# A graph layer on one core: table pieces one operation a step, the last step and the merge reordered, semaphores cleared inside the loop

## The chip, the cores and the metric

One core of one Trainium2 chip runs the kernel. The metric is the device time of one execution in microseconds (us); less is better. Engines: PE is TensorE (PEld its weight loads), DVE is VectorE, ACT is ScalarE, POOL is GpSimd, SP is SyncE. An engine takes its instructions in the order written; engines wait for one another by semaphores. POOL issues the indirect transfers (gathers and scatters), SP the plain ones.

## The reference, cut to what matters

```python
N, E, H, D = 6250, 200000, 8, 32
h = (layernorm(x) @ W.T).reshape(N, H, D)
alpha = einsum(h[src], a_src) + einsum(h[dst], a_dst)
alpha = alpha + sum(relu(edge_attr @ edge_W.T + edge_b) * h[dst])
alpha = where(alpha >= 0, alpha, 0.2 * alpha)
ex = exp(alpha - segment_max(alpha, dst)[dst])
out = segment_sum(h[src] * ex / segment_sum(ex, dst)[dst], dst) + bias
x = x + out
x = x + mixture_of_2_experts(layernorm(x))      # with a layernorm of its own
```

The edges come sorted by `dst`, about 32 to a node.

## The kernel before, in words

A **prologue** loads the edges, sorts them into rows of four slots (all four of one destination node) and writes per-node rows (`scr["rows"]`) and the tables of the first group of blocks to memory. A block is 128 rows; there are 440 blocks, 4 to a step, so 110 **steps** in `edge_loop`, written out without a loop instruction. 128 blocks (32 steps) make a group; the tables of group i+1 are made on DVE, a piece at the end of each step of group i, by `expand(i, u)` with u the number of the step in its group (three groups are made so, since the first is made in the prologue).

In a step q, for each of its blocks b:
- POOL (`gather`, line 1044) issues four indirect transfers, each 128 node rows into `src_in`. It waits for the block of two steps ago to be read (`weighted`) and for the near copy of the block before (`near`).
- SP loads attributes, windows, places and flags of step q+2 and stores the sums of step q-1 (line 954).
- PE: `front` (line 1091 `p_enc`, line 1098 `p_pick`), `add_up` (line 1119, eight records a block, the weighted sum into `p_sum`), and once a step `turn_rows` (line 1103, after DVE's `row_top`) and `turn_back` (line 1108).
- ACT: copies `near` (line 1241) and `sums` (line 1262), makes `hot` and the exponentials `p_turn` (line 1249).
- DVE: `front` (lines 1319, 1323), `scores` (lines 1331 to 1339, ending in `row_top`), `scan` (lines 1346, 1351), `fall` (line 1357), `weigh` (line 1369, the values times the weights, four a step). Blocks 2 and 3 of a step are weighed in the step after.

The **pieces of the table**: at u = 0 to 15 `move_words` and `move_attrs` by turns; at u = 16 `make_rows_of` (lines 175 to 198); at u = 17 a cast of 128x1536 values to bf16 and a subtraction of it (lines 207, 209); at u = 18 a second cast and subtraction and a third cast (lines 207, 209, 211); at u = 19 to 23 (`TURNED_AT`) five turned copies (line 1514, from a PE transpose, line 1128). SP stores the tables after its step u = 22 (`STORED_AT`) and they are read from u = 28 on (`LOADED_AT`).

**The end.** Neighbouring blocks can share a node; a *merge* adds up the pieces at block ends (880 items in 7 tiles). Order before:
- DVE `last` (line 1580): step 108, `place_gains` (lines 1455 to 1460), step 109, `chain_tops` (lines 1470 to 1480), `scale_parts` (line 1488; `scale_part`, lines 1484 and 1486, seven tiles, all after one wait for all seven gathered tiles; then `over`, line 1502).
- PE `last` (line 1195): step 108, `count_blocks` (line 1159, then a wait for `place_gains`, then line 1164), step 109 in the loop's own order (`add_up` of blocks 2 and 3 of step 108 inside it), `merge_items` (lines 1172, 1175, 1182, 1185).
- SP `last` (line 988): stores of steps 107 to 109, each one transfer, a wait for their landing, then 56 `sem_clear` (line 1000) of the prologue's semaphores.
- POOL `last` (line 1048): six gathers of early items (line 1058), a wait for all stores, the seventh (line 1063), then seven scatters (line 1070), each waiting for ACT's `whole` (line 1300). Then the block ends: all engines meet, and the **epilogue** begins with POOL at line 1716.

`make_items` (lines 1552 to 1578) runs on DVE after step 98; SP stores the items after step 99 (`ITEMS_AT`) and loads them after step 101.

Of the kernel before, what the change touches and what calls it, by code (L numbers as in the profile page):

```python
# [200 lines left out]
def part_attrs(nc, x, i, attrs, parts):  # L201


    of = parts[:, EF * i:EF * (i + 1), :]
    x.wait()
    if i < 2:
        x.link(nc.vector.tensor_copy(of, attrs))
        x.wait()
        x.link(nc.vector.tensor_tensor(attrs, attrs, of, ALU.subtract))
    else:  # L210
        x.link(nc.vector.tensor_copy(of, attrs))


def prologue(nc, a, scr, keep):

    with Scope(nc) as m:
# [363 lines left out]
        def _(dve):  # L580
# [165 lines left out]
            for i in range(3):  # L746
                part_attrs(nc, x, i, planes[:, 1:, :], parts)
# [46 lines left out]
TURNED_AT = 2 * WAY_BITS + 3  # L794
# [8 lines left out]
def edge_loop(nc, a, scr, keep):  # L803

    with Scope(nc) as m:
# [58 lines left out]
        def over_rows(rows, n):  # L864
# [15 lines left out]
        item_parts, together, parts_in = keep["parts"], keep["together"], keep["pool_dma"]["parts"]  # L880
# [17 lines left out]
            fall scale scaled_up scales made chained whole last_up over put""".split()  # L898
# [23 lines left out]
        def _(sp):  # L922
# [65 lines left out]
            def last():  # L988
# [5 lines left out]
                for k in (STEPS - 2, STEPS - 1):  # L994
                    store(straight(k))
                for one in s_stored:
                    sp.wait_ge(one, 16 * STEPS // RING)

                for one in keep["spent"]:
                    nc.sync.sem_clear(one)  # L1000
# [9 lines left out]
            for k in range(RING):  # L1010
                body(straight(k))
            for i in range(GROUPS - 1):
                for u in range(turn):
                    if u == LOADED_AT:
                        sp.wait_ge(s["table_stored"], 48 * (i + 1))
                    body(straight(RING + i * turn + u))
                    if u == STORED_AT:
                        store_group(i, P)
            for k in range(RING + (GROUPS - 1) * turn, STEPS - 2):
# [8 lines left out]
        def _(pool):  # L1028
# [19 lines left out]
            def last():  # L1048
# [29 lines left out]
        def _(pe):  # L1078
# [75 lines left out]
            def count_blocks():  # L1154
# [5 lines left out]
                up.then_inc(s["gains_up"], 1)  # L1160
# [960 lines left out]
```

## Time and profile before

| what | value |
|---|---|
| runs | 2942.6 us median of 3 (2940.24 to 2943.18) |
| the profiled execution | 2941.56 us, of which the span is 2939.8 us |
| busy share of the span | PE 76%, DVE 77%, POOL 63%, ACT 35% |
| granted TensorE clock, mean of the span | 0.859 |
| steps 0 to 109, first to last `row_top` | 189.0 to 2429.8 us |
| epilogue, first instruction | 2482.16 us |

A row of the timeline reads: start, duration, engine, line, operation, output <- inputs, count, and in brackets how long the engine sat idle before it and what ended that. "issue" as a releaser means that the profile shows no wait. In the page's part 5 a group shows its busy time and mean duration, then the idle time just before its instructions.

### The profile page before, as it was taken

To read this page: it belongs to the slowest core of one execution; us is meant where nothing else is said; L and a number is where in the kernel's file an instruction comes from. 1 tells how busy PE (TensorE), PEld (TensorE's weight loads), DVE (VectorE), ACT (ScalarE), POOL (GpSimd) and SP (SyncE) were. 2 spreads that over 40 slices of the span, in tenths; PEclk is the share of its full clock that TensorE was granted. 3 is DMA by queue.
4 is the path that set the end of the run, shared out by engine and by line. 5 is a ranking of instruction groups with operands and counts; after the bars stand their busy time and mean duration, and the time that the engine had idled before them with its cause. 6 is when DMAs were issued, how large, how long until landed. Compare 5 with 4: busy or idle time off the path is not lost. (4 is left out here: it accounts for less than half of the span.)

```text
span 2939.8 us, 35382 instructions
## 1 busy us (share of the span) xinstructions
PE 2226.7 (76%) x8570; PEld 1478.2 (50%) x8570; DVE 2276.7 (77%) x3634; ACT 1028.9 (35%) x2823; POOL 1866.4 (63%) x1993
## 2 busy tenths in 40 slices
PE   0857777787777777777777787777777774689998
PEld 0524545454454444454454454445444442168887
DVE  7858898988888999888888989888888883813224
ACT  2723333333333333333333333333333331533332
POOL 2267777777777777777777777777777773462000
PEclk9968788878879888789888888888888887789999
DMA  9456666657666666656666666566666652210000
GB/s 268 171 163 185 175 187 178 185 160 217 183 181 192 181 182 188 173 173 206 192 185 180 191 178 184 168 184 207 181 191 171 198 164 63 70 33 14 18 22 34
DMA packets 236703, 468.62 MB, mean 159 GB/s; under 512 B 53417, under 2 KB 144250, under 8 KB 236270
## 3 DMA queue, kind: packets, MB, share of 16 engines
q0 software_dynamic: 90000, 262.14, 32.7%
q1 hardware_dynamic: 145678, 204.28, 21.6%
q8 instruction: 59, 0.97, 0.1%
q14 instruction: 118, 0.97, 0.1%
q10 hardware_dynamic: 848, 0.26, 0.0%
HBM read 379.04 MB, written 87.41 MB: 159 GB/s over the span
## 5 line engine op out<-in xcount | busy, mean ns | idle before, releaser
L1044 POOL DMA_INDIRECT src_in<-t_node_rows,row_src x1760 | 1690.0, 960 | 570.3 <-issue 492.9
L1119 PE MATMUL p_sum<-weighted,hot 128*128 128x264 f32 x3520 | 1097.7, 466 | 365.1 <-issue 241.0
L1119 PEld LDWEIGHTS p_sum<-weighted,hot 128*128 128x128 f32 x3520 | 771.2, 228 | 676.7 <-issue 356.5
L1319 DVE SCALAR_TENSOR_TENSOR prod<-p_enc,near 128x512 f32<-128x512 f32 x880 | 561.4, 678 | 79.4 <-ACT near L1241 76.2
L1369 DVE TENSOR_TENSOR weighted<-src_in,p_turn 128x1024 f32<-128x1024 f32 x440 | 533.9, 1214 | 100.7 <-PE p_turn L1108 65.3
L1323 DVE TENSOR_REDUCE dots<-prod 128x32 f32<-128x1024 f32 x440 | 536.9, 1220 | 15.2
L1262 ACT COPY sums<-p_sum 128x264 f32<-128x264 f32 x440 | 165.1, 375 | 729.3 <-PE p_sum L1119 725.0
L1241 ACT COPY near<-p_pick 128x272 f32<-128x272 f32 x440 | 170.5, 387 | 559.7 <-PE p_pick L1098 559.7
L1098 PE MATMUL p_pick<-win,hotT 128*128 128x272 f32 x880 | 362.4, 498 | 0.6 <-issue 0.6
L1091 PE MATMUL p_enc<-expander,attrT 30*128 30x256 bf16 x1760 | 308.1, 300 | 5.4 <-DMA attrT<-t_block_attr 5.4
L1091 PEld LDWEIGHTS p_enc<-expander,attrT 30*128 30x128 bf16 x1760 | 174.3, 121 | 119.9 <-issue 79.2
L1098 PEld LDWEIGHTS p_pick<-win,hotT 128*128 128x128 f32 x880 | 146.3, 209 | 103.2 <-issue 101.5
L1981 DVE TENSOR_TENSOR acc<-acc,p_y 128x256 f32 (+1 forms) x49 | 20.6, 421 | 206.3 <-PE p_y L1793 201.3
L1783 PE MATMUL p_up<-x2T,w 128*128 (+2 forms) x800 | 175.3, 378 | 6.4 <-DMA b<-in_L_ffn_b 6.4
L1219 ACT ACTIVATE apart<-node_at,row_near 128x128 f32<-128x128 f32 x440 | 177.0, 402 | 0.0
L1793 PE MATMUL p_y<-w,act_h 128*128 128x256 f32 x784 | 173.2, 379 | 0.0
L1783 PEld LDWEIGHTS p_up<-x2T,w 128*128 128x128 f32 x800 | 150.9, 192 | 26.9 <-DMA b<-in_L_ffn_b 6.5
L1793 PEld LDWEIGHTS p_y<-w,act_h 128*128 128x128 f32 x784 | 148.9, 190 | 20.2
L1858 ACT ACTIVATE act_h<-p_up,b 128x256 f32<-128x256 f32 (+1 forms) x200 | 92.1, 470 | 158.3 <-PE p_up L1783 157.3
L1103 PE MATMUL p_turn<-ident,row_top 128*32 128x128 f32 x110 | 32.8, 298 | 144.8 <-DVE row_top L1339 144.8
L1223 ACT ACTIVATE hot<-apart 128x128 f32<-128x128 f32 x440 | 137.1, 311 | 13.9
L1331 DVE TENSOR_TENSOR raw<-dots,src_in 128x128 f32<-128x128 f32 x110 | 32.3, 294 | 98.2 <-DMA src_in<-t_node_rows,row_src 97.3
(356 smaller groups left out, 1582.7 us busy)
## 6 DMA issues: line engine op xcount, KB each, us to landing
win<-t_node_rows SPq DMA_DIRECT2D x440, 136.0 KB, 3.1
t_block_sums<-sums SPq DMA_DIRECT2D x110, 528.0 KB, 3.6
hotT<-t_block_places SPq DMA_DIRECT2D x110, 256.0 KB, 4.3
src_in<-t_node_rows,row_src POOLq DMA_INDIRECT x1760, 2.8
attrT<-t_block_attr SPq DMA_DIRECT2D x330, 36.0 KB
t_node_rows<-out_rows SPq DMA_DIRECT2D x49, 136.0 KB, 1.7
x<-in_x SPq DMA_DIRECT2D x4, 1536.0 KB, 27.0
out_x<-x SPq DMA_DIRECT2D x48, 128.0 KB
```

Source lines behind the costliest of these rows:

```text
L1044: pool.indirect_dma_start(src[:, q.par, b, k, :], None, scr["rows"], bass.IndirectOffsetOnAxis(ap=row_src[:, group % 2, k, at_block:at_blo ...
L1091: last = nc.tensor.matmul(p_enc[(PAIRS * b + half) % len(p_enc)][:, j, :], slots, keep["expander"][:, :], start=True, stop=True)
L1098: nc.tensor.matmul(p_near, hotT[:, q.par, b, :], win[:, q.par, b, :], start=True, stop=True).then_inc(s["picked"], 1)
L1119: last = nc.tensor.matmul(p_sum[b % 2][:, 0:ROW], hot[:, q.par, b, :], weighted[:, b, k, :], start=(k == 0), stop=(k == W - 1))
L1219: nc.scalar.activation(apart[:, :], keep["node_at"][:, :], ACT.Abs, bias=row_near[:, group % 2, at_block:at_block + 1]).then_inc(s["apart" ...
L1241: nc.scalar.copy(near[:, q.par, b, :], p_near).then_inc(s["near"], 1)
L1262: nc.scalar.copy(sums[:, q.par, b, :], p_sum[b % 2][:, 0:ROW]).then_inc(s["sums"], 1)
L1319: nc.vector.scalar_tensor_tensor(prod[:, 2 * half:2 * half + 2, :], p_enc[(PAIRS * b + half) % len(p_enc)][:, :, :], 0.0, near[:, q.par, b ...
L1323: nc.vector.tensor_reduce(dots[:, q.par, b, :, :].rearrange("p k h -> p (k h)"), prod[:, :, :].rearrange("p k (h d) -> p (k h) d", h=H), A ...
L1369: nc.vector.tensor_tensor(heads(weighted[:, b, :, 0:D]), heads(src[:, q.par, b, :, 0:D]), spread(p_weight[:, b, :, :], HD), ALU.mult).then ...
L1783: last = nc.tensor.matmul(p_up[n % 4][:, 0:cols], w1[:, k, i, f * P:(f + 1) * P], x, start=(i == 0), stop=(i == 1))
L1793: last = nc.tensor.matmul(p_y[u][:, :], act_h[:, b, n, u * P:(u + 1) * P], w2[:, k, f, :], start=(n == 0), stop=(n == TOPK * hidden - 1))
```

## The change

`part_attrs` is split in two functions, `round_attrs` (a cast) and `leave_attrs` (a subtraction), and u = 17 to 21 take one of them each; the turned copies move to u = 22 to 26. `make_items` is cut in two, run after steps 98 and 99, and SP's transfers of the items move one step later. The clears of semaphores move from SP's end into the steps, one a step. In the end the order of DVE and PE changes, the last store is cut in two with a semaphore of its own, and so is the wait for the seventh gather.

```diff
-TURNED_AT = 2 * WAY_BITS + 3
+TURNED_AT = 2 * WAY_BITS + 6
...
@@ SP, last()
-                for k in (STEPS - 2, STEPS - 1):
-                    store(straight(k))
+                store(straight(STEPS - 2))
+                q = straight(STEPS - 1)
+                for b0, b1 in ((0, Q - 1), (Q - 1, Q)):
+                    sp.wait_ge(s["sums"], Q * q.s + b1)
+                    sp.dma_start(rows[q.s, :, b0 * ROW:b1 * ROW], sums[:, q.par, b0:b1, :].rearrange("p q e -> p (q e)")).then_inc(s["last_stored"], 16)
...
-                for one in keep["spent"]:
-                    nc.sync.sem_clear(one)
...
@@ SP, the steps
                     body(straight(RING + i * turn + u))
+                    if spent:
+                        nc.sync.sem_clear(spent.pop())
...
-                if k == ITEMS_AT:
+                if k == ITEMS_AT + 1:
                     items_out()
-                if k == ITEMS_AT + 2:
+                if k == ITEMS_AT + 3:
                     items_in()
...
@@ POOL, last()
                 for one in s_stored:
-                    pool.wait_ge(one, 16 * STEPS // RING)
+                    pool.wait_ge(one, 16 * (STEPS // RING - (1 if one is s_stored[q.par] else 0)))
+                pool.wait_ge(s["last_stored"], 32)
...
-                                        bass.IndirectOffsetOnAxis(ap=keep["item_of"][0:last_n, t:t + 1], axis=0)).then_inc(parts_in, 16)
-                pool.wait_ge(parts_in, 16 * ITILES)
+                                        bass.IndirectOffsetOnAxis(ap=keep["item_of"][0:last_n, t:t + 1], axis=0)).then_inc(last_part_in, 16)
+                pool.wait_ge(parts_in, 16 * (ITILES - 1))
+                pool.wait_ge(last_part_in, 16)
...
@@ PE, count_blocks()
+            def add_gains():
+
                 pe.wait_ge(s["hots"], GROUPS)
                 for g in range(GROUPS):
...
@@ PE, merge_items(), after the transposes of the scales
+                add_gains()
                 for t in range(ITILES - 1):
                     pe.wait_ge(s["made"], t + 1)
...
-                    if t == 1:
+                    if t == 2:
                         pe.wait_ge(s["past"], 2)
...
-                    if t == 3:
+                    if t == 4:
                         pe.wait_ge(s["at_made"], 1)
...
@@ PE, last()
                 body(straight(STEPS - 2), 1)
                 count_blocks()
-                body(straight(STEPS - 1), 0)
-                for b in range(2, Q):
-                    add_up(straight(STEPS - 1), b)
+                q = straight(STEPS - 1)
+                add_up(q.prev(), 2)
+                pe.wait_ge(s["row_top"], q.s + 1)
+                turn_rows(q)
+                add_up(q.prev(), 3)
+                turn_back(q)
+                for b in range(Q):
+                    add_up(q, b)
                 merge_items()
...
@@ DVE, scale_parts()
+                dve.wait_ge(s["scaled_up"], ITILES)
...
+                dve.wait_ge(parts_in, 16 * (ITILES - 1))
+                for t in range(ITILES - 1):
+                    scale_part(t)
+                dve.wait_ge(last_part_in, 16)
+                scale_part(ITILES - 1)
+                dve.wait_ge(s["last_up"], 1)
+                nc.vector.tensor_copy(over, p_over).then_inc(s["over"], 1)
                 dve.wait_ge(s["past_up"], 1)
                 nc.vector.tensor_copy(sum_row, p_past[:, 0:P]).then_inc(s["past"], 1)
...
@@ DVE, expand()
-                elif k == 2 * WAY_BITS + 1:
-                    part_attrs(nc, x, 0, attrs, parts)
-                elif k == 2 * WAY_BITS + 2:
-                    part_attrs(nc, x, 1, attrs, parts)
-                    part_attrs(nc, x, 2, attrs, parts)
+                elif k <= 2 * WAY_BITS + 5:
+                    part, left = divmod(k - 2 * WAY_BITS - 1, 2)
+                    (leave_attrs if left else round_attrs)(nc, x, part, attrs, parts)
...
@@ DVE, last()
                 body(straight(STEPS - 2))
+                q = straight(STEPS - 1)
+                for b in range(2, Q):
+                    weigh(q.prev(), b)
+                scores(q)
+                scan(q)
+                fall(q)
+                for b in range(Q):
+                    weigh(q, b)
+                chain_tops()
                 place_gains()
-                body(straight(STEPS - 1), False)
-                for b in range(2, Q):
-                    weigh(straight(STEPS - 1), b)
-                chain_tops()
                 scale_parts()
...
@@ DVE, the steps
                         add_bias(tile)
+                    begin_items()
+                if k == RING + (GROUPS - 1) * turn + 1:
                     make_items()
```

## Rows read from the trace of the kernel before

**Rows 1.** The page's part 5: POOL's gathers in all the steps.
```profile
L1044 POOL DMA_INDIRECT src_in<-t_node_rows,row_src x1760 | 1690.0, 960 | 570.3 <-issue 492.9
```

**Rows 2.** Line 1044 by itself, in three stretches: count, ns min/median/max, first and last start.
```profile
L1044 POOL DMA_INDIRECT src_in<-t_node_rows,row_src x64: 943/949/2484, 599.7 to 683.7; - x64
...
L1044 POOL DMA_INDIRECT src_in<-t_node_rows,row_src x64: 943/949/2481, 1910.5 to 1993.7; - x64
...
L1044 POOL DMA_INDIRECT src_in<-t_node_rows,row_src x241: 945/949/1425, 885.6 to 1189.3; - x121
```

**Rows 3.** Timeline of POOL, steps u = 17 to 19 of the first group.
```profile
602.16 1.59 POOL L1044 DMA_INDIRECT src_in<-t_node_rows,row_src  x1 [0.30 <-DVE weighted L1369]
604.06 1.49 POOL L1044 DMA_INDIRECT src_in<-t_node_rows,row_src  x1 [0.30 <-issue]
...
623.90 2.48 POOL L1044 DMA_INDIRECT src_in<-t_node_rows,row_src  x1 [0.30 <-issue]
...
638.94 0.94 POOL L1044 DMA_INDIRECT src_in<-t_node_rows,row_src  x1 [1.29 <-ACT near L1241]
```

**Rows 4.** Timeline of DVE, ends of steps u = 17 and u = 18 of the first group.
```profile
601.98 0.95 DVE L207 CAST l_parts<-kept_planes 128x1536 bf16<-128x1536 f32 x1
...
623.51 1.76 DVE L209 TENSOR_TENSOR kept_planes<-kept_planes,l_parts 128x1536 f32<-128x1536 f32 x1
625.31 0.96 DVE L211 CAST l_parts<-kept_planes 128x1536 bf16<-128x1536 f32 x1
```

**Rows 5.** Busy time by stretch: step u = 19; length, PE, PEld, DVE, ACT, POOL, PEclk, DMA, GB/s.
```profile
627.50:648.60 21.10, 18.67 (x59) 11.60 (x59) 17.23 (x25) 6.80 (x21) 15.24 (x17) 0.69 0.55 159
```

**Rows 6.** Timeline of POOL, after SP has sent the items out.
```profile
2248.79 0.95 POOL L1044 DMA_INDIRECT src_in<-t_node_rows,row_src  x1 [2.42 <-DVE weighted L1369]
```

**Rows 7.** SP: line 1000 by itself, and SP's waits of the whole span (total, times, longest).
```profile
L1000 SPq EVENT_SEMAPHORE_RANGE_CLEAR  x56: 25/30/49, 2452.1 to 2455.8; - x56
...
SPq L954 <- ACT sums L1262: 913.5, 110, 20.3
...
SPq L805 <- PEq L805: 26.3, 1, 26.3
```

**Rows 8.** Timeline of DVE, from the end of step 108 through the merge.
```profile
2426.94 0.16 DVE L1455 COPY l_parts<-p_pick 128x4 f32<-128x4 f32 x1 [2.50 <-PE p_pick L1159]
...
2428.86 0.28 DVE L1331 TENSOR_TENSOR raw<-dots,src_in 128x128 f32<-128x128 f32 x1
...
2440.27 4.62 DVE L1369 TENSOR_TENSOR weighted<-src_in,p_turn 128x1024 f32<-128x1024 f32 x4 [2.33 <-ACT p_turn L1249]
...
2444.80 0.92 DVE L1470 SCALAR_TENSOR_TENSOR l_parts<-kept_planes,l_parts 8x440 f32<-8x440 f32 x1
...
2450.42 1.06 DVE L1480 TENSOR_TENSOR l_parts<-l_parts,src_in 8x880 f32<-8x880 f32 x1
...
2456.32 0.43 DVE L1484 TENSOR_TENSOR kept_planes<-kept_planes,src_in 128x256 f32<-128x256 f32 x1 [2.86 <-DMA kept_planes<-t_block_sums,item_of_in]
```

**Rows 9.** Busy time by stretch, as in rows 5: the middle of what rows 8 show.
```profile
2428.86:2440.27 11.41, 8.15 (x26) 5.51 (x26) 4.60 (x10) 1.39 (x6) 1.10 (x1) 0.70 0.09 26
```

**Rows 10.** Timeline of PE, the stretch of rows 8.
```profile
2428.99 2.11 PE L1164 MATMUL p_pick<-l_words_turned,l_parts 128*50 128x128 f32 x8 [2.09 <-DVE l_words_turned L1460]
...
2432.78 3.52 PE L1119 MATMUL p_sum<-weighted,hot 128*128 128x264 f32 x8 [1.36 <-issue]
...
2441.59 7.36 PE L1119 MATMUL p_sum<-weighted,hot 128*128 128x264 f32 x32 [1.74 <-DVE weighted L1369]
...
2456.88 4.23 PE L1175 MATMUL p_enc<-kept_planes 128*6 128x264 f32 x12 [3.74 <-DVE kept_planes L1486]
```

**Rows 11.** Timeline of POOL, the same stretch and the start of the epilogue.
```profile
2452.81 0.93 POOL L1063 DMA_INDIRECT kept_planes<-t_block_sums,item_of_in  x1 [22.85 <-DMA t_block_sums<-sums]
...
2463.02 1.03 POOL L1070 DMA_INDIRECT t_block_sums<-src_in,chain_to  x1 [9.27 <-ACT src_in L1300]
...
2482.16 0.54 POOL L1716 MEMSET acc<- 128x528 f32 x1 [10.45 <-POOLq L805]
```

More of the change, by code:

```diff
@@ L198, in make_rows_of, with part_of, round_attrs, leave_attrs @@
     x.link(nc.vector.tensor_scalar(flags[:, 1:P], new[:, 1:P], -BIG, None, ALU.mult))
-def part_attrs(nc, x, i, attrs, parts):
-    of = parts[:, EF * i:EF * (i + 1), :]
+def part_of(parts, i):
+    return parts[:, EF * i:EF * (i + 1), :]
+def round_attrs(nc, x, i, attrs, parts):
     x.wait()
[L206 to L211, printed above, removed]
+    x.link(nc.vector.tensor_copy(part_of(parts, i), attrs))
+def leave_attrs(nc, x, i, attrs, parts):
+    x.wait()
+    x.link(nc.vector.tensor_tensor(attrs, attrs, part_of(parts, i), ALU.subtract))
 def prologue(nc, a, scr, keep):
@@ L879, in edge_loop @@
         over = over_rows(ITILES - 1, ROW)
-        item_parts, together, parts_in = keep["parts"], keep["together"], keep["pool_dma"]["parts"]
+        item_parts, together = keep["parts"], keep["together"]
+        parts_in, last_part_in = keep["pool_dma"]["parts"], keep["pool_dma"]["last_part"]
         p_scales = p_enc[0][:, 0, 0:ITILES * H].rearrange("p (t h) -> p t h", h=H)
@@ L897, in edge_loop @@
             tops_in gains_up gains hots past_up past carry at_made at_up sum_at twice chain_run chain_tops
-            fall scale scaled_up scales made chained whole last_up over put""".split()
+            fall scale scaled_up scales made chained whole last_up over put last_stored""".split()
         s = {n: m.sem("l_" + n) for n in names}
@@ L993, in last @@
                                  keep["tops"][q * H:(q + 1) * H, :, :].rearrange("h n e -> h (n e)")).then_inc(s["tops_in"], 16)
-                for k in (STEPS - 2, STEPS - 1):
-                    store(straight(k))
+                store(straight(STEPS - 2))
+                q = straight(STEPS - 1)
+                rows = scr["sums"][0:BLOCKS * P, :].rearrange("(n p q) e -> n p (q e)", q=Q, p=P)
+                for b0, b1 in ((0, Q - 1), (Q - 1, Q)):
+                    sp.wait_ge(s["sums"], Q * q.s + b1)
+                    sp.dma_start(rows[q.s, :, b0 * ROW:b1 * ROW], sums[:, q.par, b0:b1, :].rearrange("p q e -> p (q e)")).then_inc(s["last_stored"], 16)
                 for one in s_stored:
-                    sp.wait_ge(one, 16 * STEPS // RING)
-                for one in keep["spent"]:
-                    nc.sync.sem_clear(one)
+                    sp.wait_ge(one, 16 * (STEPS // RING - (1 if one is s_stored[q.par] else 0)))
+                sp.wait_ge(s["last_stored"], 32)
             for k in range(RING):
@@ L1564, in make_items @@
                 nc.vector.tensor_copy(item_i[:, :, 0], sum_row_at[:, :]).then_inc(s["items_made"], 1)
+            def make_items():
+                y.wait()
                 y.link(nc.vector.tensor_tensor(last_new[:, :], item[:, :, 1], item[:, :, 0], ALU.not_equal))
@@ L2063, in build @@
     with Scope(nc) as m:
-        pool_dma = {n: m.sem("s_pool_" + n) for n in ("enc_loaded", "enc_moved", "subs", *(f"runs{g}" for g in range(GROUPS)), "parts")}
+        pool_dma = {n: m.sem("s_pool_" + n) for n in ("enc_loaded", "enc_moved", "subs", *(f"runs{g}" for g in range(GROUPS)), "parts", "last_part")}
         acc_loaded = [m.sem(f"s_acc_loaded{g}") for g in range(5)]
```

31 lines of the change are left out of this document (15 added, 16 removed).

## The prediction

> **What bounds the kernel now.** I read the page's costliest groups first, then line 1044 by itself, then the timelines of the engines where its rhythm breaks, then the merge. In the steps the longest queue is POOL's gathers: 1690.0 us busy and 570.3 idle over 1760 of them [rows 1], so (1690.0 + 570.3) / 110 = 20.5 us a step, nearly the whole step. The reader is to see that most of the idle time is the 0.30 us which stands before every gather [rows 3] with nothing to wait for: a gather costs 0.949 + 0.30 = 1.25 us, 16 of them 20.0 us a step. POOL is the bound of the steps; another engine costs time only where it makes POOL late. Where the table's last pieces are made, 64 gathers take 683.7 - 599.7 = 84.0 us from first to last start in the first group and 83.2 in the third [rows 2] (the second lies between), against 63 x 1.25 = 78.8. So about 5.2 + 5.0 + 4.4 = 14.6 us are lost in the three groups. That is all that the split could give back.
>
> The loss has two kinds. Three gathers are longer than 0.95, by 0.64, 0.54 and 1.53 [rows 3], exactly while DVE casts and subtracts [rows 4]: the one at 623.90 ends at 626.38, when the last cast ends (626.27). That is 2.7 us of held gathers. The rest, some 2 us, is waiting for others, as the 0.99 over the usual 0.30 at 638.94 [rows 3]: DVE comes late out of u = 18, PE stands still, its granted clock is 0.69 on average in the next step [rows 5], a mean of the levels 2.4 and 1.2 GHz, and `near` comes late.
>
> After the steps nothing covers anything: from the end of step 108 to the epilogue, 2424.4 (2426.94 less 2.50 idle [rows 8]) to 2482.16 [rows 11], is one chain of waits.
>
> **The change part by part.** *The split.* DVE's work is unchanged: three casts of 0.95 and two subtractions of 1.76 a group [rows 4]. What changes is how much lies between two `row_top`s: 2.7 and 3.7 us in two steps become 0.95 to 1.76 in five. I take the waits away, 2 us a group, and leave 0.5 for new small ones. The held gathers stay, since each operation still holds POOL once: three casts by 0.64 and two subtractions by 0.54 [rows 3] make 3.0. The loss is then 3.5 us a group, 10.5 in all: **4.1 us less**. Bounds: at best the five steps lose as little as those at u = 0 to 15, where DVE has short pieces: 303.7 us over 240 gathers [rows 2], 1.265 each, 1.0 us lost in 63, a gain of 14.6 - 3.0 = 11.6. At worst each subtraction holds POOL 1.53 as at 623.90 and one wait of 1.0 stays: 1.9 + 3.1 + 1.0 = 6.0 a group, 3.4 us slower. I take the value from the casts' own rows, since they are the same operations.
>
> *The turned copies* move three steps later, past SP's store of the tables. They are needed only for u = 30, and the pieces have left the steps they go to: 0, at worst one wait of 1.0 a group. *Items.* After SP's small transfers of the items POOL waited 2.42 [rows 6]; they go out one step later, into the same traffic, with `make_items` halved: 0, bounds 2.1 either way. *Clears.* 56 take 3.7 us [rows 7], and SP waits 26.3 at the block's end after them, so the end gains nothing. In a step one is 0.07 us on a queue that waits 913.5 / 110 = 8.3 us a step for `sums`: 0, without that cover 3.7 in all.
>
> *The last step.* Now, after 2424.44, DVE waits 2.50 for PE, places gains until 2428.86, and only then begins step 109; the four `weigh`s start at 2440.27 [rows 8]. In the new order two `weigh`s come first (4.62 / 4 = 1.16 each), so `scores` starts at 2426.8, its gathers landed by then. From there to 2440.27 now passes 11.41 us, of which DVE works 4.60 [rows 9], 2.3 without two `weigh`s, and waits 6.8. In that wait PE runs `add_up` of block 2, 3.52 us at the low level, ahead of turning back, and later that of block 3 [rows 10]. In the new order the first of them runs beside `scores`; the wait left is, as an estimate from these rows, 6.8 - 3.5 = 3.3. So the `weigh`s start at 2426.8 + 2.3 + 3.3 = 2432.4, **7.9 earlier**.
>
> *The merge.* `weigh`s until 2437.0; `chain_tops` 6.7 (2444.80 to 2451.48 [rows 8]) until 2443.7, its table loaded since SP sends it as soon as `scan` is done; `place_gains`, 1.9 (2426.94 to 2428.86), until 2445.6. Here the change adds a wait: PE holds the `p_enc` products of the six tiles back until the gains are placed and line 1164 has run: 2.11, then 4.23 for the products [rows 10], until 2451.9. Now they end at 2456.88 + 4.23 = 2461.1. Behind PE's new wait stand the products, then DVE's `over`, ACT's `whole` and POOL's scatters, so it is on the path. The other branch is shorter: PE's `add_up`s 2433.7 to 2441.1, and from their end to the seventh tile on DVE 7.4 (2448.95 to 2456.32 [rows 8, 10]), at 2448.5; cutting the store and the wait in two therefore matters little, except that six tiles no longer wait for the seventh. Scatters start 1.9 after the products (2463.02 [rows 11]), and from there to 2482.16 nothing changes. So **9.2 us less**. Bounds: with line 1164 and the products in half the time 3.2 more, 12.4. With all six `add_up`s at 3.52 the `weigh`s start some 3.4 later, the `add_up`s end at 2451.2, and POOL has the seventh tile at 2458.6; scatters at 2459, a gain of 4.
>
> *Sum.* 4.1 + 9.2 = 13.3. The profiled execution took 2941.56 (span 2939.8), 1.0 under the median of the runs shown, 2942.6. 2941.6 - 13.3 = 2928.3; on the median's scale **2929 us**.
>
> **The rivals.** (a) *PE at the low level through the last step.* For it: its clock is 0.70 in that stretch now [rows 9]. Against: PE stands still less in the new order. The merge gives 4 instead of 9.2: 2934. (b) *Only casts hold POOL.* The gather at 604.06 [rows 3] would be long for another reason; the five operations hold 1.9 a group, the loss is 2.4, the gain 7.4: 2926. Against: that gather starts 1.1 us after the cast has ended, while the subtraction runs. The Trainium skill, page "SBUF — State Buffer", section "Who interferes with whom", states this rule: casts in a two-port mode shut GpSimd out, while `tensor_tensor` meets only its reads, not descriptor writing, which it marks as inferred. By that rule the time is 2926; the row at 604.06 speaks against it. (c) *The split gives nothing*, since five operations alone meet POOL more often than five in a row: loss as now or up to 3.4 more, 2933 to 2937. (d) *Slower: PE sinks to the low level in all five split steps.* Place: u = 17 to 21. The step at 627.50 took 21.10 with the clock at 0.69 [rows 5]; with a mean piece of (3 x 0.95 + 2 x 1.76) / 5 = 1.3 it is 22.4, 2.4 over POOL's 20.0, 12 a group where 4.9 is lost now: 21 more, less 9.2: 2954. It decides from 8 us lost a group on. Against it: at u = 0 to 15 pieces of this size cost 0.25 us a step [rows 2].
>
> **How the numbers follow.** The forecast has 0.66, (a) 0.12, (b) 0.08, (c) 0.10, (d) 0.04. The range 2921 to 2938 takes in (a), (b), most of (c) and the bounds but for their far ends together. 0.2% is 5.9 us, about what a measurement can tell here; under 2936.7 lie the forecast, (a) and (b) nearly whole and most of (c). Faster 0.88, same 0.09, slower 0.03.
>
> **What would show it.** Right: line 1044 over the same 64 gathers takes 81 to 83 us; the cast and subtraction rows still have gathers of 1.3 to 2 us beside them; no wait of `near` near 1.3 at u = 19; the four `weigh`s start about 15.8 - 7.9 = 8 us after the end of step 108's DVE work, the first scatter about 29.5 after it (now 38.6), the clears stand in the steps. Wrong: the 64 gathers still at 84 (the split is worth nothing); `add_up`s at 3.5 in the last step (a); scatters that start right after the seventh gather has landed rather than after the products (then the store is the path); an epilogue that does not shift with the scatters.

## The result, and the profile after

| what | before | after |
|---|---|---|
| 20 runs each, median (lowest to highest) | 2940.52 us (2933.91 to 2946.97) | 2926.19 us (2922.03 to 2936.51) |
| ratio, 95% interval | | 0.9954, 0.9947 to 0.9961 |
| the profiled execution (its span) | 2941.56 (2939.8) | 2928.69 (2926.9) |
| granted TensorE clock, mean of the span | 0.859 | 0.858 |

The change takes 14.3 us off, 11.5 to 15.6 by the interval (0.39 to 0.53% of 2940.5). The forecast was 13.3 us and 2929. Single executions of one kernel lie up to 10 us from their median, so terms of 1 to 5 us are read from traces here, several of one code side by side.

In the lines of the new kernel, the gathers of line 1044 are now at 1058, `weigh` at 1395, the cast at 209, the subtraction at 215, the placing of the gains at 1481 to 1486, `add_up` at 1136, the products before `over` at 1196, the scatters at 1087, the first instruction of the epilogue at 1754. Steps are counted s = 0 to 109, so piece u of the first group is made at the end of step s = u + 2. **T0** is the end of DVE's weighing of block 1 of step 108: 2424.44 before, 2420.16 after (2418.95 + 1.21).

**The pieces.** The same 64 gathers of each group as in [rows 2], line 1058 by itself (count, ns min/median/max, first and last start):

```profile
L1058 POOL DMA_INDIRECT src_in<-t_node_rows,row_src x64: 942/946/1993, 598.2 to 679.9; - x64
...
L1058 POOL DMA_INDIRECT src_in<-t_node_rows,row_src x64: 942/946/2299, 1253.6 to 1335.1; - x64
...
L1058 POOL DMA_INDIRECT src_in<-t_node_rows,row_src x64: 942/946/2002, 1909.0 to 1990.6; - x64
```

81.7, 81.5 and 81.6 us where it was 84.0, 83.9 and 83.2: inside the 81 to 83 of the forecast. (The third cast now comes behind the 64th gather, so what it costs is not in these numbers.) The gathers at the casts and subtractions, from POOL's timeline of the first group:

```profile
586.59 0.94 POOL L1058 DMA_INDIRECT src_in<-t_node_rows,row_src  x1 [1.91 <-DVE weighted L1395]
593.17 0.94 POOL L1058 DMA_INDIRECT src_in<-t_node_rows,row_src  x1 [1.89 <-ACT near L1267]
600.67 1.61 POOL L1058 DMA_INDIRECT src_in<-t_node_rows,row_src  x1 [0.30 <-DVE weighted L1395]
...
621.34 1.98 POOL L1058 DMA_INDIRECT src_in<-t_node_rows,row_src  x1 [0.30 <-issue]
...
641.13 1.13 POOL L1058 DMA_INDIRECT src_in<-t_node_rows,row_src  x1 [0.30 <-issue]
...
658.83 0.95 POOL L1058 DMA_INDIRECT src_in<-t_node_rows,row_src  x1 [0.30 <-issue]
660.08 1.99 POOL L1058 DMA_INDIRECT src_in<-t_node_rows,row_src  x1 [0.30 <-issue]
```

and DVE's timeline beside it:

```profile
600.51 0.95 DVE L209 CAST l_parts<-kept_planes 128x1536 bf16<-128x1536 f32 x1
...
620.75 1.75 DVE L215 TENSOR_TENSOR kept_planes<-kept_planes,l_parts 128x1536 f32<-128x1536 f32 x1
641.20 0.95 DVE L209 CAST l_parts<-kept_planes 128x1536 bf16<-128x1536 f32 x1
659.50 1.75 DVE L215 TENSOR_TENSOR kept_planes<-kept_planes,l_parts 128x1536 f32<-128x1536 f32 x1
```

Each operation now stands alone, and each still makes one gather long: by 0.66 and 0.18 at the casts (by 0.58 at the third, 682.14, not shown), by 1.03 and 1.04 at the subtractions. The gather of 621.34 ends at 623.32, 0.82 after the subtraction's end (622.50); the one of 660.08 ends at 662.07, 0.82 after 661.25. The wait for `near` of 1.29 in u = 19 [rows 3] is gone. The two waits of 1.9 at the top stand ahead of the five pieces; they will matter below.

**The end.** Timeline of DVE from step 108 on, to be read beside [rows 8]:

```profile
2418.95 3.47 DVE L1395 TENSOR_TENSOR weighted<-src_in,p_turn 128x1024 f32<-128x1024 f32 x3
...
2427.33 4.61 DVE L1395 TENSOR_TENSOR weighted<-src_in,p_turn 128x1024 f32<-128x1024 f32 x4 [0.35 <-ACT p_turn L1275]
2431.86 0.92 DVE L1496 SCALAR_TENSOR_TENSOR l_parts<-kept_planes,l_parts 8x440 f32<-8x440 f32 x1
...
2438.47 0.14 DVE L1481 COPY l_parts<-p_pick 128x4 f32<-128x4 f32 x1
...
2440.30 0.19 DVE L1517 COPY src_in<-p_enc 128x48 f32<-128x48 f32 x1
```

Timeline of PE, beside [rows 10]:

```profile
2422.54 2.05 PE L1136 MATMUL p_sum<-weighted,hot 128*128 128x264 f32 x8
...
2424.54 1.95 PE L1136 MATMUL p_sum<-weighted,hot 128*128 128x264 f32 x8
...
2439.57 0.59 PE L1192 MATMUL p_enc<-ident,src_in 8*128 8x8 f32 x7 [3.55 <-ACT src_in L1323]
2440.44 1.45 PE L1184 MATMUL p_pick<-l_words_turned,l_parts 128*50 128x128 f32 x8 [0.28 <-DVE l_words_turned L1486]
2441.82 4.20 PE L1196 MATMUL p_enc<-kept_planes 128*6 128x264 f32 x12
```

Timeline of POOL, beside [rows 11]:

```profile
2438.98 0.97 POOL L1079 DMA_INDIRECT kept_planes<-t_block_sums,item_of_in  x1 [13.79 <-DMA t_block_sums<-sums]
2447.93 1.02 POOL L1087 DMA_INDIRECT t_block_sums<-src_in,chain_to  x1 [7.97 <-ACT src_in L1326]
...
2455.29 0.97 POOL L1087 DMA_INDIRECT t_block_sums<-src_in,chain_to  x1 [1.23 <-ACT src_in L1326]
2457.59 0.94 POOL L1087 DMA_INDIRECT t_block_sums<-src_in,chain_to  x1 [1.33 <-ACT src_in L1326]
2468.96 0.54 POOL L1754 MEMSET acc<- 128x528 f32 x1 [10.43 <-POOLq L811]
```

| after T0, us | before | forecast | after |
|---|---|---|---|
| the four `weigh`s of step 109 | 15.83 | 8.0 | 7.17 |
| the first scatter | 38.58 | 29.4 | 27.77 |
| the epilogue | 57.72 | 48.5 | 48.80 |

The reader should see two things. PE's `add_up`s of blocks 2 and 3 of step 108 take 2.05 and 1.95 beside DVE's `scores` and `scan`; before, the first of them took 3.52 [rows 10]. And the lead of the first scatter, 10.8 us, has shrunk to 8.9 at the epilogue: scatters 6 and 7 wait 1.23 and 1.33 instead of 0.30. Busy time by stretch, from the first scatter to the epilogue (length, PE, PEld, DVE, ACT, POOL, PEclk, DMA, GB/s), with step 109 up to the `weigh`s ahead of it:

```profile
2420.16:2427.33 7.17, 6.40 (x30) 4.87 (x30) 4.58 (x9) 2.48 (x9) 3.81 (x5) 1.00 0.34 102
...
2447.93:2468.96 21.03, 8.97 (x23) 3.76 (x22) 0.49 (x2) 2.13 (x6) 6.82 (x8) 0.58 0.12 44
```

The granted clock is 1.00 (2.4 GHz throughout) in the last step, where it was 0.70 [rows 9], and 0.58 in the scatters' stretch, a mean with 1.2 GHz (0.50) for most of it: PE's products for the last tiles run at the low level, and POOL waits for ACT's copies of them. The clock's own records put the low level at two places here, from 21.1 to 24.5 us after T0, in the six tiles' products (4.20), and from 31.3 on.

### The profile page after: what moved, and what is told of

Its sections match the earlier page's. It is cut to its first block and busy times, and to the rows that moved or that the text cites. A ratio compares the mean times of both kernels' runs of the same rounds, so it can differ in the third digit from the quotient of the medians.

```text
span 2926.9 us, 35385 instructions
## 1 busy us (share of the span) xinstructions
PE 2238.2 (76%) x8570; PEld 1492.7 (51%) x8570; DVE 2273.0 (78%) x3634; ACT 1025.6 (35%) x2823; POOL 1860.7 (64%) x1993
## 5 line engine op out<-in xcount | busy, mean ns | idle before, releaser
L1136 PEld LDWEIGHTS p_sum<-weighted,hot 128*128 128x128 f32 x3520 | 782.2, 231 | 676.6 <-issue 363.4
L1120 PE MATMUL p_turn<-ident,row_top 128*32 128x128 f32 x110 | 31.8, 289 | 124.1 <-DVE row_top L1365 124.0
L1275 ACT ACTIVATE p_turn<-below 128x128 f32<-128x128 f32 x110 | 30.9, 281 | 201.2 <-PE p_sum L1136 200.6
```

The costliest lines, as they stand in the source:

```text
L1136: last = nc.tensor.matmul(p_sum[b % 2][:, 0:ROW], hot[:, q.par, b, :], weighted[:, b, k, :], start=(k == 0), stop=(k == W - 1))
```

## The experiments

Ratios are to the kernel before on the same chip, with a 95% interval. In the traces I compare two stretches of each group: **A** runs from the first gather of s = 18 (u = 16) to that of s = 24 (u = 22), **B** from there to the first gather of s = 34 (the next group's u = 0); the same for s = 50 and s = 82. A and B together cover every step in which something of the pieces could pay or cost. The border between them does not keep the pieces apart: with the split the third cast of a group holds a gather of B.

**1. The split alone**

```diff
-TURNED_AT = 2 * WAY_BITS + 3
+TURNED_AT = 2 * WAY_BITS + 6
...
+                    part, left = divmod(k - 2 * WAY_BITS - 1, 2)
+                    (leave_attrs if left else round_attrs)(nc, x, part, attrs, parts)
```

Expected: 

> The kernel before with the split alone (part functions, turned copies three steps later). Theory of the prediction: the split is worth 4.1 us, 1.4 a group, and what a group gains stays: about 0.14% less than before, and against the trace of before the first gather of each step is ahead by 1.4 more after each of the three groups. Rival, from the trace of the changed kernel (steps u = 19 to 21 gain 2.5 to 3 us of lead in every group, and the lead of the first two is gone again by u = 15 of the next group): POOL is not alone the bound of the steps, a lead runs into the other engines and melts; only the last group's gain, 2.5 to 3 us, reaches the end, about 0.09% less. Rival of no gain: the same time as before.

Measured: 2937.46 us, ratio 0.9985 (0.9976 to 0.9995), 4.4 us less. Every later trace of a kernel with the split adds to it; the table that settles it stands after experiment 7.

**2. The new order of the end alone**

```diff
-                for k in (STEPS - 2, STEPS - 1):
-                    store(straight(k))
+                store(straight(STEPS - 2))
...
+                for b0, b1 in ((0, Q - 1), (Q - 1, Q)):
...
-                place_gains()
-                body(straight(STEPS - 1), False)
...
                 chain_tops()
+                place_gains()
                 scale_parts()
...
```

Expected: 

> The kernel before with the new order of the last step and of the merge alone; the clears stay at SP's end, the pieces of the table and the items as before. Theory: all of the second term of the sum is here: from the end of DVE's work on step 108 to the epilogue's first instruction 48.8 us as in the changed kernel (57.7 before), 8.9 less, 0.30% less in all; the steps before are as before. Rival: the clears, 3.7 us on SP behind the last store, stood in the way once the end is shorter: then 52 us or so and 0.18%.

Measured: 2931.45 us, ratio 0.9963 (0.9950 to 0.9977), 10.9 us less; in the trace T0 to epilogue is 49.55. The clears behind SP's last store cost nothing: 49.55 with them, against 48.80 in the trace of after and 49.5 in three later traces without. So the first theory holds, with the 8 to 9 us in the trace inside the interval of the times (6.8 to 14.7).

**3. The clears and the items alone**

```diff
+                    if spent:
+                        nc.sync.sem_clear(spent.pop())
...
-                for one in keep["spent"]:
-                    nc.sync.sem_clear(one)
...
+                    begin_items()
+                if k == RING + (GROUPS - 1) * turn + 1:
                     make_items()
```

Expected: 

> The kernel before with the clears moved into the steps and the items cut and moved a step, nothing else. Theory of the prediction: 0, the time of before within 0.05%. Rival, since the gathers of the changed kernel are 1.6 us ahead by step 17, where nothing but the clears differs: 1.5 us less (0.05%), by the same steps. Second rival: the items' move is worth up to 2.1, seen as a shorter wait of POOL after the items went out (2.42 before).

Measured: 2939.94 us, ratio 0.9995 (0.9985 to 1.0005): no difference that can be told. POOL's wait of 2.42 after the items [rows 6] stands in this trace too (at 2270.65). The lead of 1.6 us by step 17, on which the rival rested, is there in the trace of experiment 2 as well (3.6, of which 2.2 at the very first gather), whose steps are the old ones: it is scatter between executions, and the trace of before was late in those steps.

**4. The rows of the table cut over three steps too**

```diff
-                elif k == 2 * WAY_BITS:
+                elif k <= 2 * WAY_BITS + 2:
...
-TURNED_AT = 2 * WAY_BITS + 6
+TURNED_AT = 2 * WAY_BITS + 8
```

Expected: 

> The changed kernel with the rows of the table, still 4.8 us of DVE in one step (u = 16), cut over three steps as well (u = 16 to 18); pieces and turned copies go two steps later, the store of the tables with them. Theory: the 3.3 to 3.5 us that POOL still waits or is held in the gathers of step s = 20 come from this step; cut in three it leaves about 1 us, 2.4 us a group less: 7 us if a lead stays (0.25% under the changed kernel), 2.4 us if only the last group's lead reaches the end (0.08%). Rival: the same time, since more lone operations hold more gathers.

Measured: 2926.59 us, ratio 0.9954 (0.9939 to 0.9970), the changed kernel's own. Yet the trace shows what was aimed at: A takes 122.4 instead of 126.5, and the waits in s = 20 and 21, 2.8 to 3.3 us a group in the trace of after, are 0.15 to 0.36. So the two waits of 1.9 did come from the 4.6 us of `make_rows_of` in one step (576.04 to 580.63 in after). B gives it back: 204.6 instead of 202.7, and with two more traces of this code (experiment 9) 206.5 on average. Of these 3.7 more, 1.3 are held gathers, since the pieces come two steps later and meet theirs in B, and 2.5 are one wait a group. POOL's timeline of the second of the two traces, where it is longest (1.55, 2.05 and 0.92 in this experiment's own), the first gather of each later group:

```profile
822.79 0.94 POOL L1061 DMA_INDIRECT src_in<-t_node_rows,row_src  x1 [3.96 <-DVE row_near L1547]
...
1478.26 0.98 POOL L1061 DMA_INDIRECT src_in<-t_node_rows,row_src  x1 [4.17 <-DVE row_near L1547]
...
2133.53 0.94 POOL L1061 DMA_INDIRECT src_in<-t_node_rows,row_src  x1 [4.26 <-DVE row_near L1547]
```

The last turned copy, now at u = 28, comes too late for the gather that needs it, and costs what the cut saves in A. Turning as in the changed kernel, at u = 22 to 26 beside the pieces, was not run.

**5. The turned copies late, nothing else** (the kernel before, one profile)

```diff
-TURNED_AT = 2 * WAY_BITS + 3
+TURNED_AT = 2 * WAY_BITS + 6
```

Expected: 

> The kernel before with the five turned copies of a group three steps later (u = 22 to 26) and nothing else. Theory of the prediction: 0; gathers of s = 18 to 23 take 128 to 130 us and of s = 24 to 33 200.5 to 202 as before. Rival: the later place costs up to 1.0 a group, seen in s = 24 to 33 as 202.5 like in the changed kernel; or it frees s = 21 to 23 of them, where the held gathers are.

Measured: 2937.13 us; A 129.2 and B 201.3 on average, as before. The turned copies at u = 22 to 26 cost nothing, as forecast, and relieve nothing.

**6. The subtractions left out**

```diff
-                    (leave_attrs if left else round_attrs)(nc, x, part, attrs, parts)
+                    if left:
+                        x.n += 1
+                        nc.vector.memset(last_new[:, 2:3], 0.0).then_inc(x.sem, 1)
+                    else:
+                        round_attrs(nc, x, part, attrs, parts)
```

Expected: 

> The changed kernel without the six subtractions in the steps (u = 18 and u = 20 of each group; the second and third part of the attributes are then casts of the unreduced values, so this part of the computation is left out). Theory of the prediction: a lone subtraction holds POOL's gather, by 0.6 to 1.35 us in the changed kernel's trace: those long gathers vanish at u = 18 and u = 20, the casts' long gathers (0.2 to 0.65 over 0.95) stay, and the gathers of s = 18 to 23 take about 124.4 instead of 126.4 us. Rival, the rule that such an operation does not meet the writing of descriptors: gathers are as long as with them, at other work's hands.

Measured: 2924.73 us, ratio 0.9947 (0.9932 to 0.9961), with 0.9958 (0.9945 to 0.9971) for the changed kernel beside it. POOL's timeline where the first subtraction of the first group would stand:

```profile
599.32 1.67 POOL L1058 DMA_INDIRECT src_in<-t_node_rows,row_src  x1 [0.30 <-issue]
...
620.03 0.95 POOL L1058 DMA_INDIRECT src_in<-t_node_rows,row_src  x1 [0.30 <-DVE weighted L1395]
621.28 0.95 POOL L1058 DMA_INDIRECT src_in<-t_node_rows,row_src  x1 [0.30 <-issue]
622.54 0.94 POOL L1058 DMA_INDIRECT src_in<-t_node_rows,row_src  x1 [0.30 <-issue]
...
640.03 1.64 POOL L1058 DMA_INDIRECT src_in<-t_node_rows,row_src  x1 [0.30 <-DVE weighted L1395]
```

The long gathers beside the casts stay (599.32, 640.03), those of the subtractions are gone: at 621.28 and, not shown, from 658.58 to 661.08 all take 0.95. So a subtraction alone does hold POOL. The Trainium skill, page "SBUF — State Buffer", section "Who interferes with whom", has it that `tensor_tensor` with two SBUF inputs meets GpSimd's reads but not the writing of descriptors, and marks that as inferred. Rival (b) took this to leave the gathers alone; the trace disagrees with that, by 1.03 and 1.04 us in the rows above. But only a gather that begins while a subtraction runs is held. One already under way is not: that of 658.83 takes 0.95 although a subtraction starts at 659.50, while a cast that starts at 641.20 does hold the gather of 641.13. A hold at a gather's first read would look like this; no run here shows when POOL reads.

In the traces the time hardly follows. All 256 gathers of s = 18 to 33 and their like in the other groups, by line (busy us, mean ns, idle before and what ended it); first the changed kernel, then this one:

```profile
L1058 POOL DMA_INDIRECT src_in<-t_node_rows,row_src x256 | 246.2, 962 | 83.8 <-issue 71.1 <-DVE weighted L1395 7.4 <-ACT near L1267 5.3
...
L1058 POOL DMA_INDIRECT src_in<-t_node_rows,row_src x256 | 246.4, 962 | 83.3 <-issue 74.0 <-DVE weighted L1395 5.6 <-ACT near L1267 3.7
...
L1058 POOL DMA_INDIRECT src_in<-t_node_rows,row_src x256 | 246.2, 962 | 81.7 <-issue 72.0 <-DVE weighted L1395 5.0 <-ACT near L1267 4.8
```

```profile
L1058 POOL DMA_INDIRECT src_in<-t_node_rows,row_src x256 | 245.5, 959 | 83.6 <-issue 72.6 <-DVE weighted L1395 7.1 <-ACT near L1267 3.9
...
L1058 POOL DMA_INDIRECT src_in<-t_node_rows,row_src x256 | 244.6, 956 | 84.7 <-issue 72.7 <-DVE weighted L1395 8.9 <-ACT near L1267 3.1
...
L1058 POOL DMA_INDIRECT src_in<-t_node_rows,row_src x256 | 244.7, 956 | 83.7 <-issue 72.9 <-DVE weighted L1395 7.1 <-ACT near L1267 3.7
```

Busy falls by 1.3 a group (246.3 to 244.9 on average), idle grows by 1.1 (82.9 to 84.0), mostly waits for `weighted`. POOL, no longer held, waits for the others instead. But three groups of one trace are few, and in the runs' times this kernel is 3.2 us ahead of the changed one by the ratios, near the 3.8 that three groups of 1.3 would give, with intervals that overlap. Whether a hold of POOL is worth its length stays open.

**7. The changed kernel again**

Expected: 

> The changed kernel once more, unaltered, for a second trace of the same code beside the other runs. Theory (the sum of the parts measured alone, 4.4 + 10.9 + 1.5, or in the traces 1.9 a group and 8.3 to 8.9 at the end): the lead over the kernel before is again 13 to 16 us, and single losses of 1 to 3 us fall in other steps than in the first trace. Rival: a part of the gain depends on chance places in the steps; then 10 us or 18.

Measured: 2926.57 us, ratio 0.9958 (0.9945 to 0.9971), 12.4 us less by the ratio; T0 to epilogue 49.46. The single losses do move: this trace has waits of 1.91, 1.90 and 1.88 in s = 102 to 104, the first had one of 1.33 in s = 102.

With all traces, the stretches of a group on average in us, with the standard error:

| steps | traces, groups | A | B | A + B |
|---|---|---|---|---|
| as before (before, 2, 3, 5) | 4, 12 | 129.1 | 201.7 | 330.8 ± 0.3 |
| split (after, 1, 7, 8, 9 b, 10) | 6, 18 | 126.5 | 202.7 | 329.3 ± 0.3 |
| split, no subtractions (6) | 1, 3 | 125.5 | 203.5 | 328.9 ± 0.2 |
| split and rows cut (4, 9 a, 9 c) | 3, 9 | 122.6 | 206.5 | 329.0 ± 0.8 |

The split takes 2.5 us off A and pays 1.0 back in B: net 1.5 ± 0.4 a group, 4.6 in three. The same gathers taken apart, in us a group: *held* is what a gather takes over 0.95, *waits* what the idle time before it is over 0.30.

| steps | A: held, waits | B: held, waits | both |
|---|---|---|---|
| as before | 3.9, 5.4 | 0.3, 1.8 | 11.4 |
| split | 2.9, 4.0 | 1.2, 2.1 | 10.3 |
| split, no subtractions | 2.3, 3.6 | 0.6, 3.6 | 10.1 |
| split and rows cut | 1.4, 1.6 | 2.6, 4.6 | 10.2 |

So what B pays back is mostly held time that has moved there with the third cast and, in some groups, the second subtraction: 0.9 of 1.0. What the split saves is waiting, 1.3 in A of which 0.3 returns in B, 1.1 ± 0.4 in all. Most of the rest, some 0.4 of the 1.5, is not the split's: the median gather takes 0.949 in three of the four traces of the first row, 0.946 in five of the six of the second, and 0.003 over 256 gathers are 0.8 us (see the last section). Among traces with 0.949 the split is worth 2.1 a group (experiment 1 against before, 2 and 3), among those with 0.946 it is worth 1.1 (the other five against experiment 5).

**8. The gains placed first again** (the rest of DVE's order, and PE's, new)

```diff
                 body(straight(STEPS - 2))
+                place_gains()
                 q = straight(STEPS - 1)
...
                 chain_tops()
-                place_gains()
                 scale_parts()
```

Expected: 

> The changed kernel with the placing of the gains back ahead of step 109 on DVE; PE's order stays new. Theory: it costs 2.4 of waiting for PE's turned counts and 1.9 of work, 4.3 in all, and at the end it gives nothing back, since there it stands beside ACT's exponential of the scales: from the end of step 108 to the epilogue 53 instead of 48.8. Rival: DVE's wait is covered, because PE's add_ups of step 108 hold the exponentials of step 109 in any order: 49 to 50, and the gain of the end came from PE's order.

Measured: 2930.35 us, ratio 0.9965 (0.9953 to 0.9976); T0 to epilogue 52.26, 2.8 over experiment 7. DVE's timeline (T0 is 2414.48 + 1.21 = 2415.69):

```profile
2414.48 1.21 DVE L1395 TENSOR_TENSOR weighted<-src_in,p_turn 128x1024 f32<-128x1024 f32 x1
2418.18 0.16 DVE L1481 COPY l_parts<-p_pick 128x4 f32<-128x4 f32 x1 [2.49 <-PE p_pick L1176]
...
2426.65 2.35 DVE L1395 TENSOR_TENSOR weighted<-src_in,p_turn 128x1024 f32<-128x1024 f32 x2 [0.35 <-ACT p_turn L1275]
```

The wait of 2.49 is back and the `weigh`s start at T0 + 10.96, 3.8 later; 1.0 of that is regained at the end, so the placing there costs about 1 us. The theory (53) is right within 0.8; the gain of the end did not all come from PE's order.

**9. PE kept busy at the end, with and without the rows cut**

```diff
                 for b in range(Q):
                     add_up(q, b)
+                pe.wait_ge(s["sums"], Q * STEPS - 1)
+                for k in range(7):
+                    nc.tensor.matmul(p_sum[0][:, 0:ROW], hot[:, q.par, 3, :], weighted[:, 3, k % W, :], start=(k == 0), stop=(k == 6))
                 merge_items()
```

Expected of (a), with the rows cut: 

> The changed kernel with the rows cut over three steps, and in the end seven matmuls more whose result nobody reads, in PE's idle stretch between the last add_up and the turning of the scales. Theory: PE's granted clock falls to the low level in the merge because PE stood still there; kept busy it stays at the high level through the products, the six tiles' products take 2.1 to 2.8 instead of 4.20, scatters 6 and 7 follow by 1.28 instead of 2.2 and 2.3, and from the end of step 108 to the epilogue it is 45.5 to 47 instead of 48.8 to 49.5. Rival: the clock falls all the same (the two levels take turns whatever PE does), and the end takes 48.8 to 49.7. For the rows cut: 4 us less in the steps than the changed kernel, as the stretches of gathers u = 16 to 31 show (326.9 against 329.0 a group).

Expected of (b), without: 

> The changed kernel and only the seven matmuls that keep PE busy at the end, without the rows cut. Theory: from T0 to the epilogue 45.8 as in the run that had both, 3 to 3.6 us less than the changed kernel (0.10 to 0.12%); the steps as in the changed kernel. Rival: the last run's high level was chance; 48.8 to 49.5.

Expected of (c), as (a) once more: 

> Rows cut over three steps and PE kept busy, once more, beside the run with PE kept busy alone. Theory: the rows cut is worth 0.9 us a group net in the traces so far (what it gains at u = 16 to 21 it mostly loses by u = 31), so this is 1 to 4 us faster than the run with PE kept busy alone. Rival: no difference, since what POOL is spared comes back as waits, as with the subtractions left out.

Measured: (a) 2922.69 us, ratio 0.9937 (0.9923 to 0.9950); (b) 2926.10, 0.9955 (0.9942 to 0.9968); (c) 2927.09, 0.9957 (0.9940 to 0.9973). T0 to epilogue 45.85, 45.93 and 45.68: 3.5 less than the 49.4 that the five traces with the new end take on average, three times. PE's timeline of (a):

```profile
2433.24 3.28 PE L1231 MATMUL p_sum<-weighted,hot 128*128 128x264 f32 x14
2436.96 0.59 PE L1195 MATMUL p_enc<-ident,src_in 8*128 8x8 f32 x7 [0.44 <-ACT src_in L1329]
...
2438.96 2.85 PE L1199 MATMUL p_enc<-kept_planes 128*6 128x264 f32 x12
```

its POOL's:

```profile
2450.16 0.97 POOL L1090 DMA_INDIRECT t_block_sums<-src_in,chain_to  x1 [0.30 <-issue]
2452.02 0.94 POOL L1090 DMA_INDIRECT t_block_sums<-src_in,chain_to  x1 [0.89 <-ACT src_in L1332]
2463.40 0.54 POOL L1761 MEMSET acc<- 128x528 f32 x1 [10.44 <-POOLq L814]
```

and its busy time by stretch, columns as above:

```profile
2436.50:2449.00 12.50, 11.78 (x54) 5.91 (x53) 5.96 (x28) 2.30 (x6) 5.00 (x6) 1.00 0.12 42
2449.00:2454.00 5.00, 2.33 (x5) 0.85 (x4) 0.00 (x0) 0.76 (x2) 2.77 (x3) 0.50 0.30 104
```

PE no longer stands still for 3.55 us ahead of the scales, the granted clock stays at its high level through the products (2.85 instead of 4.20), scatter 6 follows without a wait, and only scatter 7 still waits (0.89). So the first low level in the merge did come from PE's idleness: it lies 18 to 25 us after T0 in every trace with the new end and idle PE, and in none of these three. The second did not: the clock falls 31.4 to 31.8 after T0 here, 31.3 to 31.9 there, and scatters 6 and 7 wait less because more of PE's products are done by then. The Trainium skill, page "TensorE: Matmul & The Clock Gate", section "Part 1: The HAM clock gate (the "warmup" mystery)", says that the clock is set by how busy PE has lately been; these traces agree for the first low level, and leave the second, which comes while PE works, without a cause.

In the runs' times the 3.5 us cannot be told: 0.9937, 0.9955 and 0.9957 against 0.9954 and 0.9958 for the changed kernel, intervals overlapping. Nor does (c) beat (b): the rows cut is worth nothing as it was made. No version here is clearly faster than the changed kernel by its time.

**10. PE's order of step 109 as before** (DVE's new)

```diff
-                add_up(q.prev(), 2)
-                pe.wait_ge(s["row_top"], q.s + 1)
-                turn_rows(q)
-                add_up(q.prev(), 3)
-                turn_back(q)
-                for b in range(Q):
-                    add_up(q, b)
+                body(q, 0)
+                for b in range(2, Q):
+                    add_up(q, b)
```

Expected: 

> The changed kernel with PE's order of step 109 as before: turning ahead of the add_ups of step 108, DVE's order stays new. Theory: ACT writes the exponentials of a step only after all add_ups of the step before; with turning first, add_up 2 starts 1.4 later and the second add_up ends 1.5 to 2 later, so the four weighs start about T0 + 8.5 instead of 7.17 (T0 is the end of the first block pair's weighing of step 108) at the high level of the clock, and from T0 to the epilogue it is 50 to 51. With PE at the low level 53. Rival: PE's order is worth nothing beside DVE's, 48.8 to 49.5 as in the changed kernel.

Measured: 2930.14 us, ratio 0.9957 (0.9942 to 0.9972); T0 to epilogue 50.32, 0.9 over experiment 7. DVE's `weigh`s:

```profile
2432.31 2.35 DVE L1391 TENSOR_TENSOR weighted<-src_in,p_turn 128x1024 f32<-128x1024 f32 x2 [2.06 <-ACT p_turn L1271]
```

They start at T0 + 8.27 (T0 is 2424.04 here) after 2.06 of waiting for ACT's exponentials, which in turn wait for the second `add_up` of step 108. In this run PE was at the high level there. Undone alone, the placing of the gains costs 2.8 and PE's order 0.9; the whole old end costs 8.8 (58.2 in four traces against 49.4 in five). The 5 us between belong to neither alone: they come of the two together or of what neither run undid (DVE's `weigh`s of step 108 ahead of `scores`, PE's new place for line 1164's work, the store and the wait cut in two). No run tells these apart. In all four old ends the clock drops to the low level 4.6 to 7.5 after T0, in step 109; in neither of these two does it before T0 + 21. That the missing 5 us are PE at the low level ahead of the exponentials fits the 3.52 of its `add_up` [rows 10], but no run held the clock with the old end: argued, not shown.

## Why the prediction was right, point by point

- **What bounds the kernel.** "POOL is the bound of the steps; another engine costs time only where it makes POOL late" fits the traces: with held time and waits taken off, A + B is 319.4 us in the first row of the tables and 318.9 to 319.0 in the others, so what a group gains or loses is what POOL is held and waits, but for the length of its own gathers. That a freed POOL may only wait elsewhere (with the subtractions gone, 1.3 of busy time became 1.1 of idle) rests on three groups of one trace.
- **The split, 4.1 forecast, 4.6 ± 1.3 by the traces, 4.4 by the times.** The held gathers stay, as forecast: 4.2 us a group before, 4.1 with the split. The waits fall from 7.2 to 6.1 over the same gathers, by 1.1 where the forecast took 1.5: in its own 64 gathers they vanish (about 2.0, 1.9 and 1.2 before, none after, where it left 0.5), and some come back later in the group. With the waits alone it would be 3.2 in three groups; most of the other 1.4 is the gathers' own length, which the forecast does not have. That the sum came so near is in part luck. So it is within the held time: the forecast counts three held gathers a group before, 2.7 us, and overlooks a fourth, so it is 3.0:

```profile
622.32 1.28 POOL L1044 DMA_INDIRECT src_in<-t_node_rows,row_src  x1 [0.31 <-issue]
```

  And for the split it prices a cast at 0.64 and a subtraction at 0.54, where the six traces have 0.39 and 0.90 on average: 3.0 in sum both ways, by two errors that cancel.
- **Which operation holds POOL.** Casts and subtractions both, as read from the gather of 604.06 [rows 3] against the rule of rival (b). Rival (b) falls by its mechanism: the subtractions do hold. Its time of 2926 was met, for other reasons.
- **Turned copies, items, clears at 0.** All three held (experiments 5 and 3; the clears also by experiment 2).
- **The last step.** `weigh`s 8.7 earlier where 7.9 was forecast. The estimate of the wait that is left, 3.3 us, was too long: DVE waited 1.01, 1.10 and 0.35 us, as PE ran at the high level from T0 on.
- **The merge.** The added wait of PE (the gains) was the term most over-priced: line 1164's work took 1.45, not 2.11 (in four other traces with the new end it takes 2.11, at the low level, and the first scatter comes 28.4 to 28.5 after T0), and DVE's first scaled tile was ready only at 2441.11, 0.67 after it began, so about 0.8 of it lies on the path. The placing of the gains, priced 1.9, stands beside ACT's exponential and PE's turning of the scales (2438.58 to 2440.16). With the earlier `weigh`s that made the first scatter 1.6 earlier than forecast.
- **The step that failed** is "from there to 2482.16 nothing changes". Scatters 6 and 7 came 2.0 us late in sum (0.93 and 1.03 over the usual 0.30), because PE's granted clock fell to the low level 31.3 after T0 and the last tiles' products took 1.25 instead of 0.71. This is only in part the new order's: of the four traces with the old end two have late scatters too (experiments 3 and 5, by 1.6 and 1.9 in sum), and the trace of before is one of the two without. The errors in the merge and in the scatters cancel to 0.3, which is luck: 8.9 less in the profiled execution where 9.2 was forecast, 8.8 over all traces.
- **The sum.** 4.6 + 8.8 = 13.4 from the traces, 14.3 by the times, 13.3 forecast; both terms are nearer than their parts. Rival (a) is refuted by the granted clock of 1.00 in the last step, (c) by the table, (d) by A, which fell in all 18 groups with the split.

## What to carry to other kernels

When a change moves work, compare stretches that hold the work both before and after, and take the difference apart into held time, waits and the rest: here 0.9 of a loss of 1.0 behind the moved pieces was the pieces' own held time, and a quarter of the split's gain was a shorter gather that the split did not make. Ahead of a tail without cover, look for an engine that stands still and then does the last serial work: keeping PE busy through its wait took 3.5 us off that stretch in three traces. And where single executions scatter by more than the effect, many traces of one code, cut into the same stretches, tell what medians don't.

## What was not expected of the hardware

- A subtraction of 128x1536 values from SBUF holds a gather that begins while it runs until 0.82 us after its own end (both rows above), just as a cast does. Over all traces the 66 gathers that begin 0.15 to 1.16 us after the start of a subtraction, and meet no other piece, end 0.81 or 0.82 after its end; the 48 already under way for 0.10 to 0.94 us take 0.94 to 0.95 as always. A cast also holds a gather under way for up to 0.43 us, until 0.12 after its own end (49 gathers).
- PE at work was not enough here to keep the high level: with PE kept busy the clock still fell 31.4 to 31.8 us after T0, while PE went on without a gap, in the merge's products over 6 and over 128 rows by turns. Why it fell there stays open.
- In all traces of kernels that hold the whole change a gather takes 0.946 us by the median, in before and in experiments 1, 2 and 3, which hold parts of it, 0.949. But it takes 0.946 in experiment 5 too, which has only the later turned copies, and experiment 1, with 0.949, has them as well: the length does not follow the change. Over 1760 gathers that is 5.3 us of POOL's busy time. What causes it, and how much of the measured 14.3 us it makes, is not shown.
